# A Flamingo block in fp32: the output projection transposed, and layer-norm sums by 32x32 transposes on VectorE

## What was changed

- The output projection is made transposed: the weight slice is stationary and the attention output moves, so each of four feature tiles is 128 features by 224 tokens, two of them to a PSUM bank. x1 is then already in the layout in which it is stored; the U transposes and the S transposes are gone.
- The sums for the layer norms: ScalarE squares the four tiles of x (or x1) into `q_stage`, VectorE adds the tiles (`fold`), turns 32x32 blocks, and reduces them to partial sums by partition, which go to HBM and come back gathered on 32 partitions; VectorE makes the moments of both norms from them and a 32x32 turn gives the row that is stored.
- `xT` is loaded earlier in a batch, and x is loaded as rows only for batch 0.
- Prologue: the last two query tiles are made in it, and the moments of batch 1 come later (step 0 of batch 0).
- Last batch: the second w1 tile of expert 0 goes to `ctx_raw` and waits for `s_xt_lo`, no longer to `k_stage` after all key stores; the fourth key tile, its neighbours and the hidden halves stand in other steps. The y products of the first expert no longer wait for U and S.

```diff
+    FILL = [(1, "K", 0), (1, "O", 0), (2, "K", 1), (2, "O", 1), (3, "K", 2), (3, "V", 2),
             (4, "K", 3), (4, "V", 3), (5, "V", 4), (5, "V", 5), (6, "K", 4), (7, "K", 5), (7, "K", 6), (7, "Q", 0),
-            (8, "K", 7), (8, "V", 0), (9, "K", 8), (9, "K", 9), (9, "S", 0), (9, "Q", 1), (10, "K", 10), (10, "V", 1),
+            (8, "K", 7), (8, "V", 0), (9, "K", 8), (9, "K", 9), (9, "Q", 1), (10, "K", 10), (10, "V", 1),
             (11, "K", 11), (11, "Q", 2), (11, "Q", 3)]
     FILL_FIRST = [(0, "K", 6), (1, "T", 0), (1, "T", 1), (2, "Q", 0), (3, "Q", 1), (4, "K", 7), (5, "K", 8), (6, "K", 9),
-                  (7, "V", 0), (8, "K", 10), (9, "K", 11), (9, "S", 1)]
-    FILL_0 = [(0, "Q", 6), (0, "Q", 7), (1, "K", 0), (1, "V", 7), (2, "K", 1), (2, "V", 2), (3, "K", 2),
-              (3, "V", 3), (4, "K", 3), (4, "V", 4), (5, "V", 5)] + [f for f in FILL if f[0] > 5]
-    FILL_LAST = [(0, "K", 0), (0, "K", 1), (1, "K", 2), (1, "O", 0), (1, "V", 2), (2, "K", 3), (2, "V", 3),
-                 (3, "K", 4), (3, "V", 4), (4, "V", 5), (5, "O", 1), (7, "K", 5), (8, "S", 0), (9, "U", 0), (10, "U", 1)]
+                  (7, "V", 0), (8, "K", 10), (9, "K", 11), (9, "Q", 2), (9, "Q", 3)]
+    FILL_0 = [(0, "V", 7), (1, "K", 0), (1, "K", 1), (2, "V", 2), (3, "K", 2), (3, "V", 3), (4, "K", 3),
+              (4, "V", 4), (5, "V", 5)] + [f for f in FILL if f[0] > 5]
+    FILL_LAST = [(0, "K", 0), (0, "K", 1), (1, "K", 2), (1, "O", 0), (2, "K", 3), (2, "V", 2), (3, "O", 1),
...
     BANK_0 = {(k, i): g % 3 for g, (_, k, i) in enumerate(FILL_0)}
-    BANK_BESIDE = {(k, i): g % 3 for g, (_, k, i) in enumerate(FILL_LAST)} | {("K", 5): 2, ("S", 0): 2, ("U", 0): 2, ("U", 1): 2}
-    BANK_LAST = {("O", 0): 0, ("O", 1): 1, ("U", 0): 2, ("U", 1): 3, ("S", 0): 0}
+    BANK_BESIDE = {(k, i): g % 3 for g, (_, k, i) in enumerate(FILL_LAST)} | {("K", 4): 2, ("K", 5): 2}
+    BANK_LAST = {("O", 0): 0, ("O", 1): 1}
...
-    HIDDEN_AT = {8: [(0, 0, 0), (0, 0, 1)], 9: [(0, 1, 0)], 10: [(0, 1, 1)], 11: [(1, 0, 0)], 12: [(1, 0, 1)]}
+    FOLD_AT = {-1: {7: (0,)}, 0: {6: (0,)}, B - 2: {3: (1,)}, B - 1: {4: (1,)}, B: {10: (1,)}}
+    FOLD_USUAL = {3: (1,), 4: (0,)}
+    HIDDEN_AT = {7: [(0, 0, 0)], 8: [(0, 0, 1)], 9: [(0, 1, 0)], 10: [(0, 1, 1)], 12: [(1, 0, 0), (1, 0, 1)]}
...
         x_t = x_raw[:, 0:KT * L].rearrange("p (t l) -> p t l", t=KT)
-        x1T = x_t
+        x_rows = x_raw[0:LT, 0:2 * D].rearrange("p (t d) -> p t d", t=2)
...
             if m == 1:
                 return v_flat[:, c % 2 * HALF:(c % 2 + 1) * HALF]
...
                         load_ctx(b + 1, nh, npar, {1: 0, 2: 1, 6: 2}[s])
-                    if known(b, -1) and s == 4:
-                        alone(sp, full["T"], 2)
-                        load_x(x_res[:], 1, s_x_in)
-                    if s == 4 and attends(b) and prepares(b, 2):
-                        alone(sp, full["U"], 2 * b)
-                        alone(sp, s_bn[1], 2 * b)
-                        alone(sp, s_bn[0], 2 * (b + 2))
-                        load_x(x_res[:], b + 2, s_x_in)
+                    if s == {-1: 4, 0: 5}.get(b, 2) and prepares(b, 2):
+                        load_xT(b + 2)
+                    if s == {-1: 10, 0: 8}.get(b, 7) and not known(b, B):
+                        load_sums(b)
                     if s == (11 if known(b, B - 1) else 7) and attends(b):
...
+                        load_residual(b)
+                    if s == 2 and known(b, 0):
+                        load_mr(1)
+                    if s == 11 and not known(b, -1) and prepares(b, 2):
...
+            def load_mr(n):
+                alone(sp, s_x_norm, n - 1)
                 alone(sp, s_stat_st, 16 * n)
                 for m in range(2):
-                    sp.dma_start(x_mr[:, m, :], scr["stat"][m, bass.ds(n * L, L)].partition_broadcast(P)
-                                 ).then_inc(s_mr_in, 16)
+                    sp.dma_start(x_mr[:, m, :], scr["stat"][n, m * L:(m + 1) * L].partition_broadcast(P)).then_inc(s_mr_in, 16)
+            def load_residual(b):
+                alone(sp, s_x1T_st, 16 * b)
+                if b > 0:
+                    alone(sp, s_fold, FOLD_STEPS * nth_fold(b, 1))
...
-                    alone(sp, s_x1T_st, 16 * (B - 2))
                 if known(e, 0) and c == 1:
-                    for r in range(RING):
-                        alone(sp, s_k_st[r], 16 * 2 * B)
+                    alone(sp, s_xt_lo, 2)
                 if known(e, 0) and c > 1:
...
+                if known(b, 0):
+                    store_stats(-1)
+                for s in range(STEPS):
+                    for kind, i in fills_at(b, s):
+                        if kind == "K":
+                            store_k(b, i)
+                        if kind == "Q":
+                            store_q(b, i)
+                        if (kind, i) == ("O", 1):
+                            alone(pool, s_x1, 2 * b)
+                            pool.dma_start(scr["x1T"][b - 1], x1T).then_inc(s_x1T_st, 16)
+                    if whiches(b) and s == max(FOLD_AT.get(b, FOLD_USUAL)):
+                        store_sums(b)
+                    if s == (9 if known(b, 0) else 8) and attends(b):
+                        store_stats(b)
...
                         pe.wait_ge(s_o_lo, 2 * b)
                         if known(b, 1):
                             pe.wait_ge(s_w_lo, 8)
-                    last = three_terms(ps[0:LT, :], lambda kt, a: oT[:, a, kt, i * LT:(i + 1) * LT],
-                                       lambda kt, a: w["O"][:, a, kt, :])
-                elif kind == "S":
-                    pe.wait_ge(s_rsqrt, RSQRT_STEPS * (nth("S", b, i) + 1))
-                    last = pe.transpose(ps[0:8, 0:LT], mv[:].rearrange("p w m t -> p (w m t)"), ident[0:LT, 0:LT])
-                else:
-                    pe.wait_ge(s_x1, 2 * (b - 1) + i + 1)
-                    for kt in range(KT):
-                        last = pe.transpose(ps[:, kt * LT:(kt + 1) * LT], x1[:, i, kt * P:(kt + 1) * P], ident[0:LT, 0:LT])
+                    for half in range(2):
+                        dt = 2 * i + half
+                        last = three_terms(ps[:, half * L:(half + 1) * L],
+                                           lambda kt, a: w["O"][:, a, kt, dt * P:(dt + 1) * P], lambda kt, a: oT[:, a, kt, :])
...
                             turns(TURNS[kind, i])
                         fill(b, kind, i)
                     if known(b, B - 1) or known(b, B) and s == 0:
                         for c, k, half in HIDDEN_AT.get(s + STEPS * (b - B + 1), ()):
                             hidden(0, c, k, (half,))
+                    if known(b, B) and s == 3:
+                        hidden(0, 1, 1)
+                        hidden(0, 2, 0)
+                        hidden(0, 2, 1)
...
-                        pe.wait_ge(done["S"], B + 2)
                 for dt in range(KT):
                     for k in range(2):
...
                     raise AssertionError("values leave by leave_v")
+            def square(b, which):
+                k = nth_fold(b, which)
+                if which == 0:
+                    act.wait_ge(s_xT_in, 16 * (b + 2))
                 else:
-                    if i == 0:
-                        at(act, s_x1T_st, 16 * (b - 1))
-                        if attends(b):
-                            act.wait_ge(s_x_lo, b + 1 if prepares(b) else B - 1)
-                        if known(b, B - 1):
-                            act.wait_ge(s_ew_lo[1], 1)
...
...
+            def fold(b, which):
+                k = FOLD_STEPS * (nth_fold(b, which) - 1)
+                src = x_t if which == 0 else x1T
+                t = fold_in(b)
+                pair = t.rearrange("p (w h) l -> p w h l", h=2)
+                if known(b, -1):
+                    dve.wait_ge(s_clear, 2)
+                dve.wait_ge(s_sq, nth_fold(b, which))
+                nc.vector.tensor_tensor(t[:, 0:2], t[:, 0:2], t[:, 2:4], ALU.add).then_inc(s_fold, 1)
+                dve.wait_ge(s_fold, k + 1)
+                nc.vector.tensor_tensor(t[:, 2:4], src[:, 0:2], src[:, 2:4], ALU.add).then_inc(s_fold, 1)
+                dve.wait_ge(s_fold, k + 2)
+                nc.vector.tensor_tensor(pair[:, :, 0], pair[:, :, 0], pair[:, :, 1], ALU.add).then_inc(s_fold, 1)
+                dve.wait_ge(s_fold, k + 3)
+                for h in range(2):
+                    nc.vector.transpose(pair[:, h, 1], pair[:, h, 0]).then_inc(s_fold, 1)
+                if b > -1:
+                    dve.wait_ge(s_part_st, 16 * (b + 1))
+                dve.wait_ge(s_fold, k + 5)
+                nc.vector.tensor_reduce(part[:, which], pair[:, :, 1].rearrange("p w (k i) -> p w k i", i=TB),
+                                        axis=mybir.AxisListType.X, op=ALU.add).then_inc(s_fold, 1)
...
+            def moments(b):
+                k = b + 1
+                lo, n = min(whiches(b)), len(whiches(b))
+                ws = slice(lo, lo + n)
```

(162 more changed lines are left out.)

80 lines of the change are left out of this document (38 added, 42 removed).

## The program it belongs to

```python
# x (16, 224, 512), ctx_1024 (16, 750, 512), fp32; 16 heads of 32; 8 experts, hidden size 2048
def xattn(query, key, value, Wq, Wk, Wv, Wo):
    q = (query @ Wq.T).reshape(B, L, H, D) * scale
    k = (key @ Wk.T).reshape(B, -1, H, D)
    v = (value @ Wv.T).reshape(B, -1, H, D)
    scores = jax.nn.sigmoid(jnp.einsum('blhd,bshd->bhls', q, k))
    o = jnp.einsum('bhls,bshd->blhd', scores, v).reshape(B, L, E)
    return o @ Wo.T

def ffn(x, w1, b1, w2, b2):
    tokens = x.reshape(E, T, D)                      # expert e has batches 2e and 2e+1, T = 448
    h = jax.nn.gelu(jnp.einsum('etd,edf->etf', tokens, w1) + b1[:, None, :])
    return (jnp.einsum('etf,efd->etd', h, w2) + b2[:, None, :]).reshape(B, S, D)

x = x + jnp.tanh(g_xattn[0]) * xattn(layernorm(x), ctx_1024, ctx_1024, Wq, Wk, Wv, Wo)
x = x + jnp.tanh(g_ffn[0]) * ffn(layernorm(x), w1, b1, w2, b2)
```

## The kernel as it stood

| | |
|---|---|
| time before, median of 3 | 1717.65 us (1716.29 to 1717.78) |
| profiled execution | 1717.5 us, span 1716.0 us, mean granted TensorE clock 0.993 |
| TensorE matmul, busy | 1690.3 us (99%), 12525 instructions |
| TensorE weight load, busy | 1510.3 us (88%) |
| ScalarE, busy | 777.0 us (45%) |
| VectorE, busy | 682.3 us (40%) |
| GpSimd, busy | 210.2 us (12%) |
| moved | 315.53 MB, mean 184 GB/s |

### Its profile

How to read it: one execution, slowest core, us unless ns; L and a number is a source line. 1 busy time by engine, 2 the same in 40 slices (tenths; PEclk the granted TensorE clock), 3 DMA queues, 4 the chain that set the end, 5 groups by cost and what they waited for, 6 DMA issues and landing times. The chain is left out here.

```text
span 1716.0 us, 32304 instructions
## 1 busy us (share of the span) xinstructions
PE 1690.3 (99%) x12525; PEld 1510.3 (88%) x12525; DVE 682.3 (40%) x1139; ACT 777.0 (45%) x975; POOL 210.2 (12%) x303
## 2 busy tenths in 40 slices
PE   8999999999999999999999996999999999999999
PEld 7888888888888888898888885899999999999998
DVE  5323322332332232233233223355556464555554
ACT  4545555545555545455455443434333333333332
POOL 1122122122122121122121120000000000000000
PEclk9999999999999999999999998999999999999999
DMA  7887687686687686787786683545263535435351
GB/s 243 232 235 206 186 236 202 180 236 196 190 237 201 193 237 201 199 230 190 202 233 190 197 226 101 159 139 191 104 206 107 183 130 165 154 117 186 101 175 59
DMA packets 199651, 315.53 MB, mean 184 GB/s; under 512 B 25368, under 2 KB 152672, under 8 KB 199520
## 3 DMA queue, kind: packets, MB, share of 16 engines
q1 hardware_dynamic: 176176, 236.05, 49.5%
q0 software_dynamic: 23344, 77.68, 13.0%
HBM read 235.06 MB, written 78.58 MB: 183 GB/s over the span
## 5 line engine op out<-in xcount | busy, mean ns | idle before, releaser
L795 ACT ACTIVATE probs<-scores_ps 125x1792 f32<-125x1792 f32 x192 | 320.4, 1669 | 152.4 <-PE scores_ps L602 122.4
L756 PE MATMUL scores_ps<-ctx_hl,wK 128*128 128x448 f32 x1536 | 316.7, 362 | 0.4 <-ACT st_row L826 0.4
L756 PEld LDWEIGHTS scores_ps<-ctx_hl,wK 128*128 128x128 f32 x1536 | 288.0, 188 | 20.4 <-issue 0.6
L570 PE MATMUL fill_ps<-ctx_hl,wK 128*128 128x250 f32 x2304 | 297.9, 281 | 1.0 <-DVE wK L955 1.0
L570 PEld LDWEIGHTS fill_ps<-ctx_hl,wK 128*128 128x128 f32 x2304 | 280.0, 189 | 7.0 <-issue 5.7
L570 PE MATMUL fill_ps<-wV,ctx_hl 128*125 128x512 f32 x1152 | 281.1, 395 | 0.0
L570 PEld LDWEIGHTS fill_ps<-wV,ctx_hl 128*125 128x125 f32 x1152 | 207.9, 185 | 46.6
L736 PE MATMUL fill_ps<-wQ,wV 128*128 128x448 f32 x1152 | 245.7, 368 | 0.4 <-DVE wV L1109 0.4
L529 POOL DMA_DIRECT2D k_scr<-k_stage x192 | 139.2, 725 | 792.1 <-DVE k_stage L1037 597.5
L736 PEld LDWEIGHTS fill_ps<-wQ,wV 128*128 128x128 f32 x1152 | 217.5, 189 | 18.1 <-DVE wV L1109 0.6
L602 PEld LDWEIGHTS scores_ps<-q_st,k_st 96*125 96x125 f32 x1536 | 191.9, 190 | 30.2 <-DMA k_st<-k_scr 13.9
(11 more groups left out here) (85 smaller groups left out, 1274.0 us busy)
## 6 DMA issues: line engine op xcount, KB each, us to landing
k_st<-k_scr SPq DMA_DIRECT2D x576, 125.0 KB, 3.8
v_sb<-w_in SPq DMA_DIRECT2D x94, 512.0 KB, 4.5
k_scr<-k_stage POOLq DMA_DIRECT2D x192, 250.0 KB, 4.7
ctx_raw<-ctxT_in SPq DMA_DIRECT2D x48, 500.0 KB, 5.7
q_st<-q_scr SPq DMA_DIRECT2D x192, 112.0 KB, 3.4
probs<-w_in SPq DMA_DIRECT2D x32, 512.0 KB, 3.8
x_res<-x_in SPq DMA_DIRECT2D x32, 448.0 KB, 4.3
q_scr<-q_stage POOLq DMA_DIRECT2D x64, 224.0 KB, 5.6
```

Source lines behind the costliest of these rows:

```text
L570: last = pe.matmul(out_, lhsT(kt, a), rhs(kt, c), start=(kt == 0 and t == 0), stop=(kt == KT - 1 and t == 2))
L756: last = pe.matmul(y_ps[:, dt, 0:T], w2[:, slot, a, k, dt * P:(dt + 1) * P], hid_hl[:, slot, d, k, :], start=(c == 0 and k == 0 and t == 0 ...
L795: nc.scalar.activation(probs[0:ST, s % VISIT], scores_ps[0:ST, :, 0:2 * L], ACT.Sigmoid, scale=SCALE).then_inc(s_probs, 1)
```

## A guess before measuring

TensorE was taken to bound the kernel almost everywhere. 15 us (its work) + 5 (prologue) + 13.5 (last batch) = 33.5 us, less 1 us for small stalls, gave 1685 us, range 1678 to 1693; faster 0.95.

## Measured

New time over old: 0.9839, so faster.

| | before | changed kernel |
|---|---|---|
| time, median of 4 | 1716.99 us (1716.29 to 1717.78) | 1689.3 us (1685.1 to 1694.84) |
| profiled execution | 1717.5 us, span 1716.0 us, clock 0.993 | 1685.1 us, span 1683.4 us, clock 1.000 |
| TensorE idle in the span (span less busy) | 25.7 us | 16.4 us |
| VectorE busy | 682.3 us | 753.4 us |

The ratio is 0.9839 (95% interval 0.982 to 0.9859), so the change makes the kernel 27.7 us faster by the medians. Two words used from here on: a time "by starts" is the distance between the starts of two operations, and "half clock" is a granted TensorE clock of 0.50.

The account below looks back on a forecast made before the run.

Parts of the forecast that it names:

- TensorE's work: Per batch: eight x1 transposes removed, 11.2 us over 16 batches, and the output projection's new form, 3.5 us; together about 15 us.
- the prologue: Query matmuls come first, so TensorE's 3.35 us wait for VectorE's moments goes: up to 6 us, taken as 5 us.
- the last batch: SyncE's wait for all key stores goes, with 13.37 us lost and some 3 us of slow clock: net 13.5 us.
- small stalls: Where square and fold sit between the drains: 1 us lost.
- the single statistics transpose: In each batch, beside the eight transposes removed: it adds next to nothing.
- The new wait of that batch: Last key fill's split, store and gather, some 10 us, against 8 us of TensorE work: 2 to 3 us come back.
- the wait for the moments: In the prologue, TensorE's 3.35 us wait for VectorE: with the query matmuls first, it has no cause.
- The other rival, full memory traffic: Late-broadcast run's rival, batch 0: full traffic leaves a 2 to 4 us wait in step 5 to 8; no chance given.
- The way to slower: Square and fold delay sigmoids and key drains over 2 us per batch, gathers stall VectorE: near 1722 us; slower 0.03.

## Review

### Why the prediction was right, and where its steps missed

The prediction said 1685 us (1678 to 1693) with 15 us from TensorE's work, 5 from the prologue, 13.5 from the last batch and 1 lost to small stalls. The median is 1689.3 us, 27.7 less than before, and the profiled execution 1685.1. That execution meets the 1685 us in part by luck. In its trace TensorE's work gave 17.1 us for 15 (14.9 in the middle and 2.2 in the last stretches of attention), the prologue 2.6 for 5, the last batch 14.8 for 13.5, and the experts took back 1.9 for 1: the sum is 32.6 us for 32.5 because the errors cancel. The main causes are two, of nearly equal size:

**TensorE's work in each batch (forecast 15 us, right in kind and a little small).** The kernel is bound by TensorE there: in the middle batches of the changed kernel it has no idle time, though VectorE works 71 us more in all. A batch takes 64.47 us by starts where it took 65.56, about 17 us over 16 batches. The two marks in the kernel before are:

```profile
492.65 3.61 PE L619 MATMUL heads_ps<-probs,v_sb 125*32 125x224 f32 x72
...
558.21 4.75 PE L619 MATMUL heads_ps<-probs,v_sb 125*32 125x224 f32 x96
```

Of the 1.09 us, 0.70 are the eight transposes and 0.08 the scores behind them, which took 0.95 us by starts for 0.87; 2 x 0.11 are the new form of the output projection. The prediction had the single statistics transpose add next to nothing; it measured 0.11 us (its step takes 5.01 us for 5.12). With only the eight transposes put back into the changed kernel, waited for by nobody, it took 1700.6 us, 11.3 us more, for a forecast of 11.2.

**The wait in SyncE's order in the last batch (forecast 13.5 us net, confirmed in kind).** SyncE waited there for all key stores before it issued a w1 tile (weights of the first expert), and the key gathers stood behind that: 13.37 us of idle, and then half clock. SyncE's queue in the kernel before:

```profile
1066.10 0.35 SPq L436 DMA_DIRECT2D k_stage<-w_in  x1
1066.60 1.27 SPq L333 DMA_DIRECT2D k_st<-k_scr  x3
```

The queue had issued nothing for 20.8 us before the first of these, from 1045.31 us; in the changed kernel the w1 tile is issued at 1027.48 us, and the next gathers at 1029.02. The kernel before with this one wait and the tile's place changed took 1704.63 us, 11.7 us less; the changed kernel with the wait put back took 1699.41 us, some 11 us more, with 9.90 us of idle and the half clock back in its trace. In the traces the change of place is worth 12.0 to 12.6 us. The last batch and the passage to the experts gained 17.0 us. Some 2.2 of these are the projections and transposes of two batches. About 3 more come from the drain of the last key, which no longer stands behind VectorE's moments: in the kernel that had the new place alone it cost a wait of 1.81 us and 1.3 us of lower clock behind it. About 1 us went back to the longer waits for sigmoids and for a w1 tile. That the order of the drain gave those 3 us is read from the two traces; no run changed it alone.

**The new wait of that batch (forecast 2 to 3 us, for the last key).** This step missed in its cause. It priced the last key at a store of 4.7 us and a gather of 3.8 us against 8 us of TensorE work. In the changed kernel the stores of the last two keys landed in 3.2 us and the gathers there in 2.8 us at the median, and TensorE came to the scores that read the key 10.0 us after its fill (1041.32 to 1051.33 us), waits for sigmoids included, so the key was there in time. What TensorE waits for in three steps, 0.62 us each, is the sigmoid, since a step there has only one half of a hidden product (1.23 us by starts) beside 1.67 us of sigmoid. The price was about 1.9 us; that this is near the forecast is luck.

**The prologue (forecast 5 us, measured 2.6).** The step that failed is the sentence that the wait for the moments "has no cause" any more once the query matmuls come first. The 3.35 us and the half clock behind them did go, but other waits of 4.1 us came. (The sum was loose as well: its two terms, 3.35 and 4.85 - 2.83, make 5.4 us and not "up to 6".) At the scores of step 3 the changed kernel is 2.6 us ahead, of which 0.7 were there already at the first query fill (17.61 us for 18.34). A wait of 1.17 us came because VectorE folds (29.69 to 33.03 us) before it drains a key, as the trace has it, and one of 2.93 us because SyncE holds the gather of key tile 1 behind that of the partial sums:

```profile
36.57 0.30 SPq L426 DMA_DIRECT2D gath<-part_scr  x1
36.97 2.88 SPq L358 DMA_DIRECT2D k_st<-k_scr  x6
```

With that gather moved back the 2.93 us went and 3.04 us came before the scores of step 5, and the whole kernel took 1688.57 us, the same within the noise. With the statistics' broadcast moved back as well, 2.76 us came before step 6, and it took 1687.6 us. The path that seems left is the statistics of batch 1, which the change moved from the prologue into batch 0: fold, a store of 14 KB, a gather of 14 KB, moments, a store of 4 KB, a broadcast, and then VectorE and ScalarE in their own order. That this chain alone sets the sum was not tried: nothing was run with the normalisation itself moved. The other rival, full memory traffic, isn't excluded either, as the DMA share was 1.07 to 1.09 from 42 to 50 us. What is shown is that moving these two transfers back in SyncE's queue doesn't shorten the sum.

In "DMA: Bandwidth & Descriptors", section "Anatomy of one DMA — SWDGE (gpsimd) path", the Trainium skill says that a transfer has a fixed cost of about 2 us, mostly for the receipt of the last write, whatever its size. The traces here agree in that small transfers take microseconds, but not in one cost whatever the size: to landing, the 14 KB stores took 3.0 us at the median (1.7 to 4.6), and in the first batch, at a DMA share of 1.09, the one 4 KB store of statistics took 5.5 us. The chain above has four such transfers.

**Small stalls (forecast 1 us).** The forecast put them between the drains, where square and fold sit; the middle batches have none. What was lost instead is of another kind: 1.84 us in expert 0, before the hidden products of chunk 3, where SyncE holds a w1 tile behind the gather of the last partial sums. With that gather later the wait was gone.

**Why the median lies above the profiled execution.** The profiled execution has a mean granted clock of 1.000, the other three of the changed kernel have 0.997 or 0.998. Only one of the four has a trace, so the reasons are taken from other kernels' traces. The wait of some 2.9 us in batch 0 is sometimes followed by half clock: in the execution profiled with the w1 wait put back, the same wait (2.83 us) was followed by a granted clock of 0.50 and the scores of step 3 started at 52.47 us, not at 49.27, though the two kernels do not differ up to there. Windows of the changed kernel and of that one (us; busy PE, PEld, DVE, ACT, POOL; PEclk, DMA share, GB/s):

```profile
40.00:50.00 10.00, 8.17 (x59) 7.62 (x60) 2.65 (x14) 4.50 (x5) 1.99 (x3) 1.00 1.07 262
```

```profile
44.00:48.00 4.00, 4.00 (x20) 4.00 (x20) 0.42 (x1) 2.04 (x2) 0.00 (x0) 0.50 1.03 262
```

The clock is at its higher level (2.4 GHz) in the first and at its lower (1.2 GHz) in the second, behind nearly the same idle time. The Trainium skill, in "TensorE: Matmul & The Clock Gate", section "What's actually happening", says that the moment of the change varies between executions of one kernel, as the phase of the gate is not tied to the kernel's start; these two traces agree with that. A clock of 0.998 over 1690 us is about 3 us of delay (the estimate takes half speed as the only lower level: 0.002 x 1690). Two executions fit that alone, 1688.61 us at 0.998 and 1689.98 at 0.997, beside the fastest at 1685.1. The slowest, 1694.84 us at 0.998, is 9.7 us above it; the other 6 us have the size of the slower pace of the hidden products told in the last section. That this pace differs between executions of one kernel is not shown.

**The way to slower** (square and fold hold up sigmoids and drains in every batch) didn't come: in batches 1 to 14 TensorE waited for neither; batch 0 has one such wait of 0.4 us for a key drain, besides those told above.

### What to carry to other kernels

Where one engine has no idle time, an operation taken off it is worth its distance from start to start, and that can be read before the change; where a queue that issues in order waits for something late, look at what stands behind it: here loosening one such wait gave 12 us for two lines. When a wait goes as foreseen and the time stays, follow the next milestone: here 3 us wandered from step 1 to step 5 to step 6, and what would have won them was not found. A short idle stretch of TensorE can cost its own length again by the clock (some 3 us behind 2.83 us here, none behind 2.93 us in another trace), so that a change that leaves one is judged by several executions.

### What the runs showed of the hardware that was not expected

- The hidden products of the experts ran at two paces, at a granted clock of 1.00 and with no wait. Twelve matmuls of 448 columns took 2.43 us by starts in the profiled executions of the kernel before, of the changed one and of the two runs on the wait for the w1 tile, and 2.48 us in those of three others (transposes put back; gathers late; broadcast late), whose experts do the same matmuls; the y products took 4.80 us for 24 at either pace. Over the 128 such groups of the experts that is 6.4 us. These rows are of the changed kernel and of the one with the gathers late:

```profile
1300.60 2.59 PE L780 MATMUL heads_ps<-wQ,wV 128*128 128x448 f32 x12
1303.03 4.97 PE L798 MATMUL scores_ps<-ctx_hl,wK 128*128 128x448 f32 x24
```

```profile
1303.30 2.64 PE L780 MATMUL heads_ps<-wQ,wV 128*128 128x448 f32 x12
1305.78 4.96 PE L798 MATMUL scores_ps<-ctx_hl,wK 128*128 128x448 f32 x24
```

  What sets the pace is open, and also whether it goes with the kernel or with the execution.
- An fp32r matmul cost some 18 ns beside its columns, by an estimate from these rows: by starts it took 111 ns for 224 columns (2.67 us for 24) and 232 ns for 512 (2.78 us for 12), so the 288 columns between add 0.42 ns each. The hidden products (202 ns) and the y products (200 ns), with 448 columns each, are 2 and 4 to 5 ns below that line. 48 matmuls of 224 columns have one eighth fewer columns than 24 of 512, which saves 0.64 us, and 24 matmuls more, which cost 0.42 us: 0.22 us are left, 4%.
